# Further tiles' expert weights by plain transfers with a row from a register, and a deeper gather of tokens

### Which function is being tuned?

```python
logits = x @ gate_w.T
topv, topi = jax.lax.top_k(logits, TOP_K)              # E = 64, TOP_K = 8, I = 128
rw = jax.nn.softmax(topv)
W = jnp.zeros((N, E)).at[jnp.arange(N)[:, None], topi].set(rw)
gu = jnp.einsum('nh,eih->nei', x, gu_w)
gate, up = gu[..., :I], gu[..., I:]
inter_w = jax.nn.silu(gate) * up * W[:, :, None]
out = jnp.einsum('nei,ehi->nh', inter_w, dp_w)
sh_out = (jax.nn.silu(x @ sh_gate_w.T) * (x @ sh_up_w.T)) @ sh_down_w.T
out = out + jax.nn.sigmoid(x @ sh_gate1_w.T) * sh_out
```

### What does the change do?

For the last mixture of experts (`n == 11`) SyncE issues the further tiles' weights too, in the order of the tiles: it reads the first row of the table from SBUF into a register and issues a plain transfer of 128 rows from there, on a condition that leaves it out for an empty tile. GpSimd issues none of them there. Twenty semaphores in place of twelve serve the moves by index, tokens have eight places in place of six, and in the list of turns `fetch` stands seven turns ahead of `xturn` in place of five; `fetch_w` (no longer doing anything for `n == 11`) keeps its distance.

```diff
-GATHERS, STORES, BUFFERS = 12, 9, 4
+GATHERS, STORES, BUFFERS = 20, 9, 4
...
-    return [16192 + w * i for i in range(4)] + ([15168, 2600] if n == 11 else [])
+    return [16192 + w * i for i in range(4)] + ([15168, 2600, 4096, 4800] if n == 11 else [])
...
-            order, stages = -1, [("fetch", "fetch_w"), None, None, None, None, "xturn", "up", None, "down", "give"]
+            order, stages = -1, ["fetch", None, "fetch_w", None, None, None, None, "xturn", "up", None, "down", "give"]
...
     def fetch_w(self, c, i):
 
         n, (d, expert) = c.n, c.seq[i]
-        if expert is None:
+        if expert is None and n == 5:
...
         for i, (d, expert) in enumerate(c.seq):
-            if expert is None:
+            place, needs = c.places()[i % R]
+            if expert is None and c.n == 5:
                 continue
-            place, needs = c.places()[i % R]
             for item in needs if i < R else [("proj", "edown", c.n, i - R)]:
                 self.wait_ge(self.at(*item))
-            self.dma(f"expert{i % R}", place, c.table[128 * expert:128 * expert + 128, :], "got_w", c.n, i)
+            if expert is None:
+                self.wait_ge(self.at("rows", c.n))
+                first = self.e.value_load(c.WI[0:1, d:d + 1], min_val=0, max_val=2 ** 17)
+                self.further(c, i, place, first)
+            else:
+                self.dma(f"expert{i % R}", place, c.table[128 * expert:128 * expert + 128, :], "got_w", c.n, i)
...
+    def further(self, c, i, place, first):
+
+
+        lane = f"expert{i % c.R}"
+        n = self.issued[lane] = self.issued[lane] + 1
+        sem = self.k.semaphore(lane)
+        self.e.dma_start(place, c.table[bass.ds(first & 128 * (c.E - 1), 128), :], cond=first < 128 * c.E).then_inc(sem, 16)
+        self.k.note(("got_w", c.n, i), Event(sem, 16 * n, lane, n))
```

More of the change, by code:

```diff
@@ L275, in op, with value_load @@
         return self
+    def value_load(self, *args, **kw):
+        return 0
     matmul = transpose = activation = tensor_copy = tensor_tensor = tensor_scalar = scalar_tensor_tensor = op
```

### What does the profiler show before the change?

How to read it: one execution, slowest core, us unless ns; L and a number is a source line. 1 busy time by engine, 2 the same in 40 slices (tenths; PEclk the granted TensorE clock), 3 DMA queues, 4 the chain that set the end, 5 groups by cost and what they waited for, 6 DMA issues and landing times.

```text
span 3014.1 us, 37838 instructions
## 1 busy us (share of the span) xinstructions
PE 2809.8 (93%) x14808; PEld 1777.9 (59%) x14808; DVE 1517.1 (50%) x2855; ACT 978.0 (32%) x2540; POOL 683.2 (23%) x676
## 2 busy tenths in 40 slices
PE   8999989998999999999998999999988988878888
PEld 4555555555756656687554555555555656666666
DVE  4545655766555566311467667665477661111115
ACT  2320341204443333221462322332144433333331
POOL 0150113500200000242023222110000226656640
PEclk9999999999799999999999999999999989999999
DMA  4110121100011011585000011011001037754447
GB/s 175 42 56 21 57 99 42 46 9 1 33 67 36 28 39 46 200 318 171 24 32 15 13 36 37 27 46 43 21 29 53 33 95 247 251 188 155 142 150 185
DMA packets 66677, 249.12 MB, mean 83 GB/s; under 512 B 26554, under 2 KB 28602, under 8 KB 53764
## 3 DMA queue, kind: packets, MB, share of 16 engines
q1 hardware_dynamic: 31776, 177.88, 17.5%
q0 software_dynamic: 31344, 65.30, 6.6%
q10 hardware_dynamic: 3380, 3.53, 0.4%
HBM read 274.53 MB, written 42.13 MB: 105 GB/s over the span
## 4 chain that ended last, share of the span: by engine, by line
PE 74%; DVE 13%; ACT 5%; another core or an unknown queue 3%; issue 2%; DMA 2%; POOL 1%; SPq 0%; ACTq 0%; POOLq 0%; DVEq 0%
PE P L1089 19%; PE P L1556 10%; PE P L1093 10%; PE P L1206 5%; PE P L1442 4%; PE P L1099 4%; PE P L1424 4%; PE P L1164 2%; PE P L1165 2%; PE P L1101 1%; PE P L1118 1%; ACT A L1722 1%; PE P L1415 1%; DVE A L2350 1%
## 5 line engine op out<-in xcount | busy, mean ns | idle before, releaser
L1616 ACT ACTIVATE A<-P 128x400 f32<-128x400 f32 (+4 forms) x589 | 302.2, 530 | 566.3 <-PE P L1442 170.9
L2626 DVE TENSOR_TENSOR A<-P,A 128x128 f32<-128x128 f32 (+1 forms) x141 | 44.9, 318 | 554.7 <-ACT A L1905 492.1
L1089 PE MATMUL P<-A,W 128*128 128x400 f32 x840 | 312.4, 509 | 5.4 <-DVE A L2274 2.9
L1089 PE MATMUL P<-X,W 128*128 128x400 f32 x816 | 305.0, 511 | 11.6 <-DMA W<-weights 8.8
L1089 PEld LDWEIGHTS P<-A,W 128*128 128x128 f32 x840 | 159.6, 193 | 126.4 <-issue 9.0
L1089 PEld LDWEIGHTS P<-X,W 128*128 128x128 f32 x816 | 154.7, 193 | 129.6 <-issue 16.2
L1099 PE MATMUL P<-C,A 128*128 128x128 f32 (+5 forms) x1463 | 205.3, 263 | 15.2 <-DVE A L2240 6.4
L1099 PEld LDWEIGHTS P<-C,A 128*128 128x128 f32 (+5 forms) x1463 | 166.9, 145 | 62.5 <-issue 44.5
L2757 POOL DMA_INDIRECT A<-tokens,A x141 | 144.5, 1025 | 195.5 <-issue 76.9
L1816 ACT ACTIVATE A<-P,small 100x361 f32<-100x361 f32 x256 | 142.6, 561 | 140.7 <-DVE small L2359 140.7
L1556 PE MATMUL P<-A 128*128 128x128 f32 x1280 | 159.2, 283 | 23.9 <-ACT A L1616 22.0
(11 more groups left out here) (378 smaller groups left out, 5089.6 us busy)
## 6 DMA issues: line engine op xcount, KB each, us to landing
W<-weights SPq DMA_DIRECT2D x60, 1024.0 KB, 4.8
A<-experts SPq DMA_DIRECT2D x16, 1536.0 KB
W<-experts SPq DMA_DIRECT2D x28, 768.0 KB
KT<-experts SPq DMA_DIRECT2D x15, 768.0 KB
W<-weights SPq DMA_DIRECT2D x17, 640.0 KB, 3.9
A<-experts SPq DMA_DIRECT2D x14, 768.0 KB
A<-outputs SPq DMA_DIRECT2D x12, 768.0 KB
W<-outputs SPq DMA_DIRECT2D x8, 768.0 KB
```

Of the source, the lines that this page charges most:

```text
L1089: self.e.matmul(out, a, b, start=i == 0, stop=False)
L1616: self.e.activation(out, in_, ACT.Copy).then_inc(*self.of(*item))
```

### What were the times without the change?

| | before |
|---|---|
| median of 3 runs | 3014.05 us |
| the profiled execution's own time | 3016.01 us |
| its span | 3014.1 us |
| mean granted TensorE clock | 0.969 |
| TensorE matmuls busy over the span | 2809.8 us (93%) |
| GpSimd busy over the span | 683.2 us (23%) |
| chain that ended last: TensorE / another core or an unknown queue | 74% / 3% |
| from 2480 to 2890 us: moves of tokens in / of outputs / of expert weights by index | 98 / 98 / 49 |
| from 2380 us to the end: one gather of tokens, on GpSimd (L2757) | 1.024 us |
| from 2380 us to the end: one gather of expert weights into the weight ring, on GpSimd (L2757) | 1.001 us |
| from 2480 to 2890 us: software queue / first hardware queue | 40.35 MB / 39.02 MB |

### Faster or slower?

Change in run time: -2.3%.

The kernel after the change takes 2945.23 us (median of 4 runs, 2942.36 to 2946.83), against 3013.36 us for the kernel before beside it (3008.70 to 3017.73). The ratio is 0.9771 with a 95% interval of 0.9756 to 0.9785: 68 us, or 2.3%, less. The predicted range of 2938 to 3017 us holds it, but the gain is more than twice the 30 us that were given as the likeliest.

A forecast was written before the change was run, and what follows sets the result against it. The prediction took TensorE to set the pace in the last mixture of experts, apart from short stops. From 3014 us it took 32 us of stops and gave back 2 us for register loads: 2984 us, range 2938 to 3017 us.

The forecast's parts named there:

- the 30 us that were given as the likeliest: Whole kernel: 32 us of stops saved less 2 us for register loads, 3014 to 2984 us.
- 98 us above that pace: Last mixture of experts: 98 tiles in 410 us against 312 us at TensorE's pace, mostly short stops.
- 64.2 us of waits: Last mixture of experts: ScalarE's SiLU held 15 times by a release the trace can't name, 64.2 us in total.
- half of them go, 32 us: Last mixture of experts: half of the SiLU's 64.2 us of nameless waits expected to go, 32 us.
- the smaller delays: Last mixture of experts: no gain counted beside the 32 us of stops, nothing for the clock either.
- near 2940 us: Whole kernel: the time forecast if all of the nameless stops went.
- the traffic of the software queue: Last mixture of experts: possible source of the nameless stops; if they are no matter of the gathers, 3014 us stays.
- DMA shares of 0.70 and 0.47: Until 2720 us and after: stops denser where the software queue is loaded, support for a link without proof.
- GpSimd's own time is off the path: Last mixture of experts: 49 of 245 moves removed, about 1.0 us of GpSimd each, not counted as gain.
- twenty semaphores and eight places for tokens: Last mixture of experts: they loosen GpSimd's 65.4 us of waits ahead of its token gathers.
- The way to the other side: SyncE's ordered transfers: slow register load or late place delays known experts; ten delays of 2 us give 3034 us; slower 0.13.
- The register loads: SyncE, ahead of each transfer of further tiles' weights: 2 us lost, mostly hidden on an idle engine.

### Why was the prediction wrong?

The main cause of the measured outcome: 49 moves by index (gathers of weights) are gone from GpSimd, and each of them had cost 1.4 to 1.6 us of the kernel's time. Nobody waits for their data, which is needed much later, and GpSimd's time isn't what runs out; TensorE, ScalarE and VectorE stop together, or seem to, beside rows of such moves. The change saved 68.1 us, 1.39 us a move. Its parts, put in alone or answered by a substitute:

- With the further tiles' weights by plain transfers and nothing else of the change, the kernel took 2936.5 us: 77.6 us less than 3014.05, 1.58 us a move.
- With the whole change and, in each of the 49 places, a spare gather of tokens that nobody reads, it took 3020.7 us: 75.5 us more than after the change (2945.2 us), 1.54 us a move. These gathers moved 1.86 MB in 3920 packets, the weights' had moved 16.5 MB in 7056.
- With a clearing of memory of about the same length in those 49 places it took 2940.7 us, no loss. (GpSimd's moves of the stage, 275 of 1.33 us, exceed TensorE's 356 us by 10 us at most, an estimate, so falling behind can't be the loss either.)
- With the spare gather in 25 of the 49 places it took 2979.9 us: 34.6 us more than after the change, 1.39 us a move, or 39.2 us and 1.57 against the kernel with the clearings.

So the cost goes with the number of moves, and neither with their bytes nor with the time that they take on GpSimd.

Point by point (a stop is an interval of 6 us or more from one of ScalarE's SiLUs to the next, of which each tile has one; at TensorE's own pace an interval is 3.175 us):

- The prediction took TensorE as setting the pace and counted 98 us above that pace in the tiles of the last part: this was right. From the first to the last SiLU of the 113 tiles it was 455.4 us before and 385.0 us after, 70.4 of the 72.1 us between the two profiled spans, where TensorE's pace gives 355.6 us. But only 58.0 us of it lay in long stops; 44.0 us lay in delays too short to be stops.
- It then took 64.2 us of waits (15 times ScalarE's SiLU was held by a release that the trace can't name), let half of them go, 32 us, and put nothing beside that: this is the term that failed, by its size. All 15 waits went. What the stops cost above the pace fell from 58.0 to 3.4 us, and the smaller delays, which the prediction put at nothing, fell from 44.0 to 26.7 us, with the granted clock in the first 240 us up from 0.94 to 0.99. That makes 54.6 + 17.3 = 71.9 us, of which the intervals below 3.3 us take back about 1.3. Half was no reading of the trace but a compromise between "all" and "nothing". The price that the prediction gave for all of them, near 2940 us, came within 5 us, in part by luck: the 64.2 us alone make 2950 us, and no sum in it has the 17.3 us of the smaller delays.
- It asked whether the stops come from the traffic of the software queue, and took DMA shares of 0.70 and 0.47 beside more and fewer stops as support. The moves of that queue are the cause, but not by their bytes: the spare gathers brought the stops back with a ninth of the bytes, and after the change the DMA share is 0.77 and 15 stops have become one. There were fewer stops after 2720 us, where GpSimd's rows of moves without a pause are mostly of five in place of eight; why the rows are shorter there, and whether that is the reason, is not shown.
- "GpSimd's own time is off the path" was right for its time (49 clearings of 1.07 us cost nothing), wrong for what it issues in it.
- It expected twenty semaphores and eight places for tokens to loosen GpSimd's waits. With these and the seven turns of distance alone the kernel took 3011.0 us, ratio 0.9994 (0.9979 to 1.0008): no gain. The trace of the kernel before records the landings of its moves only in part; by what it has, the last recorded part of a gather of tokens came at most 7.1 us after its start, of weights 8.1 us, while five turns of 3.18 us are 15.9 us. By this record a longer distance had little to win.
- The way to the other side, a SyncE that delays its transfers by a slow register load, did not come. In the tiles' part of the chain of the kernel after, TensorE waits for no weights.
- The register loads were put at 2 us. No run has them by themselves, but the kernel that has them and not the deeper gathers is the fastest of all (2936.5 us), so nothing shows such a cost.

The Trainium skill, "DMA: Bandwidth & Descriptors", SWDGE vs HWDGE vs iDMA, says that the issuing engine follows from what the transfer does: transpose or plain ones from SyncE or ScalarE, irregular ones from GpSimd. These runs agree: the row of a further tile's weights is an irregular address but a plain transfer, and issued as one it saved 77.6 us when nothing else was changed.

What stays open is how a move by index holds the others: its issue on GpSimd and the 80 or 144 packets that come with it were never parted. In a stop of the kernel before, TensorE's last matmul for the SiLU is shown to end at 2701.27 us, and its semaphore changes at 2704.28 us; the two that follow change at 2704.34 and 2704.39 us, though the work is shown 0.44 and 1.3 us later. Either the matmuls ran later than the trace shows, or only their signals were late. The Trainium skill, "Perfetto Trace Analysis", Summary: the profiler window per engine type, says that a matmul's end in the profile is an estimate and that the time of a semaphore's way is hidden; so the row can't decide it.

Open too is the part of the unbroken row. In the kernel before all 14 rows of eight moves without a pause ended in an interval of 6.9 to 7.4 us, and 11 of 13 rows of five in one of 4.2 us or more, so longer rows stand beside longer stops. But with 25 spare gathers there was a single interval of 6 us or more and 19 of 5 to 6 us, and half of the loss was there, so a long row is not the condition of the loss. With small clearings between the moves the kernel before took 3021.0 us, but they did not lengthen the pauses, so a row truly broken in time, with the number of moves kept, wasn't tried.

There is also a rest of 9 us: with the weights' part alone the kernel took 2936.5 us (ratio 0.9735, 0.9718 to 0.9751) and with the whole change 2945.2 us (0.9771, 0.9756 to 0.9785). The traces place most of it. In the first five intervals between SiLUs the kernel after lost 6.6 us above TensorE's pace, the whole difference of the two in that stage (385.0 against 378.5 us), and the kernel with the weights' part alone lost nothing. All five profiled kernels with the deeper gathers lost 4.1 to 7.6 us there, the three without them 0.8 us at most. In the kernel after, GpSimd issues seven moves without a pause just there. So the deeper gathers cost some us at the start of the tiles. That they cost nothing else isn't settled, as the kernel with the clearings, which has them too, took 2940.7 us, and its interval meets both.

### What carries over to other kernels?

Count the moves by index, and not only their bytes or GpSimd's busy time: if each tile of a pipeline like this one has several of them, each one that can be had as a plain transfer from another queue, with its address in a register, is worth trying, even where nobody waits for its data and its tile is mostly empty. Put a spare one in to see what one costs. A wait whose release the trace can't name, repeated in only one stage, is worth the search for what else happens at the same time on an engine that counts as idle. And where a block of such stops may have one cause that the change removes, forecast all of it or nothing, each with its chance; half of it stands for neither. Price the small delays beside the long stops too.

### What did the runs show of the hardware?

A gather or scatter of 128 rows keeps GpSimd busy for 1.0 us, and two of them start 1.33 us apart when nothing is waited for, yet the time of the tiles grows by more than that with each move. Over all kernels the time from the first to the last SiLU, divided by the moves by index of the last mixture of experts (226 without, 251 with half, 275 with all of the further tiles' moves), is nearly one number:

| kernel | first to last SiLU | moves | us a move |
|---|---|---|---|
| before | 455.4 us | 275 | 1.66 |
| after | 385.0 us | 226 | 1.70 |
| weights by plain transfers alone | 378.5 us | 226 | 1.67 |
| deeper gathers alone | 443.8 us | 275 | 1.61 |
| after, with 49 spare gathers | 456.2 us | 275 | 1.66 |
| after, with 49 clearings | 380.7 us | 226 | 1.68 |
| after, with 25 spare gathers | 424.6 us | 251 | 1.69 |
| before, with small clearings | 465.6 us | 275 | 1.69 |

TensorE's own pace of 3.175 us a tile would give 355.6 us for 112 intervals. Each time is of one profiled execution, for the deeper gathers alone one of the fastest of ten, for 25 spare gathers the slowest of four. That the ratio is a rule isn't shown: after the change 68 of the 112 intervals are at TensorE's pace and the rest are longer, and fewer than 226 moves weren't tried. Whether the 26.7 us of small delays that are left come from the moves that are left (two a tile) is open. The rows of two of these kernels, with 49 and with 25 spare gathers, first and last start of the SiLU:

```profile
L1908 ACT ACTIVATE A<-P x113: 277/278/278, 2473.6 to 2929.8; 128x128 f32<-128x128 f32 x113
```

```profile
L1908 ACT ACTIVATE A<-P x113: 277/278/279, 2473.7 to 2898.3; 128x128 f32<-128x128 f32 x113
```

And a gather by a list of row numbers that are all out of bounds is still a move: 28 of the 49 were such, and the software queue lost 31344 - 24288 = 7056 packets for 49 moves, 144 each, with or without rows. By their sizes in the trace, 2688 of these packets (21 x 128) had 6,144 bytes and the other 4368 four bytes.
